# QK projection passes placed among the first attention units, and six late units whose fp16 halves VectorE makes from PSUM

### What is the reference?

```python
# x: [1024 tokens, 512 channels] of one core; 8 heads of 64
x = group_norm(x, 32 groups)
q, k, v = split(x @ w_qkv.T + b)            # 3 x 512 columns
att = softmax((q * s) @ (k * s).T)          # per head 1024 x 1024, s = 64 ** -0.25
y = att @ v
x = x + group_norm(y @ w_out.T + b_out)
# then: linear attention with its own norms, then a quantised feed-forward layer
```

### What was edited?

The QK passes 12 to 15 move behind SC(0), SC(1) and the first three MX; they use the PSUM banks 4 and 5. ScalarE's and VectorE's work is put in the matching order; the low halves of the weight w1 move from VectorE to GpSimd. LO_DVE is gone: GpSimd makes the low half in every unit, but in the units 53, 55, 57, 59, 61 and 63 only its second 512 columns. For the first 512 columns of these units ScalarE writes the fp32 exponents back into PSUM, and VectorE makes the high half (a copy) and the low half (a subtraction) from there; SC of two units later now waits for that before it writes this bank. SC computes its second half first.

```diff
@@ -57,7 +57,7 @@
 
 YT_AT = {54: 0, 55: 1, 56: 2, 58: 3, 59: 4, 60: 5, 63: 6}
 
-LO_DVE = [54, 57, 60, 63]
+HALF_DVE = [53, 55, 57, 59, 61, 63]
 
 BK = [1, 2, 3, 4, 0, 6, 5, 7]
 
@@ -207,10 +207,13 @@
 
         def wait_lo(eng, g):
 
-            if g in LO_DVE:
-                eng.wait_ge(plo_d, LO_DVE.index(g) + 1)
-            else:
-                eng.wait_ge(plo, g + 1 - sum(u < g for u in LO_DVE))
+            eng.wait_ge(plo, g + 1)
+            if g in HALF_DVE:
+                eng.wait_ge(plo_d, HALF_DVE.index(g) + 1)
+
+        def qk_bank(p):
+
+            return p if p < 8 else p % 4 if p < 12 else 4 + p % 2
 
         def tr_bank(h):
 
...
@@ -350,7 +353,13 @@
                 if p % 4 == 0:
                     pe.wait_ge(wp_hi, p // 4 + 1)
                     pe.wait_ge(wpr_lo, p // 4)
-                pe.wait_ge(qk_lo, p - 3 if p >= 12 else p - 7)
+                if p < 12:
+                    pe.wait_ge(qk_lo, p - 7)
+                elif p < 14:
+                    pe.wait_ge(v_lo, 8)
+                    pe.wait_ge(ws_ok, CT)
+                else:
+                    pe.wait_ge(qk_lo, p - 1)
                 for c in range(CT):
                     ins = mm3(dst, wqh[:, w, c, :], wql[:, w, c, :], xh[:, c, half(p % 2)], xl[:, c, half(p % 2)], c == 0, c == CT - 1)
                 ins.then_inc(qk_mm, 1)
...
@@ -451,25 +462,24 @@
 
             pe.wait_ge(f7_in, 2)
             pe.wait_ge(m_row, 1)
-            for p in range(8, 4 * PAIRS):
+            for p in range(8, 12):
                 QK(p)
+                if p == 8:
+
+                    pe.wait_ge(memsets, 4)
+                    pe.wait_ge(sign_ok, 1)
+                    pe.wait_ge(v_lo, 7)
+                    for c in range(CT):
+                        ins = pe.matmul(PS[:, 4, :], cmean[:], wsg[:, c, :], start=c == 0, stop=c == CT - 1)
+                    ins.then_inc(cs_mm, 1)
                 if p == 10:
 
-                    pe.wait_ge(memsets, 4)
                     pe.wait_ge(s_lo, 1)
                     pe.wait_ge(mx_red, MX_AHEAD)
                     for i in range(2):
                         for s in (wsum_h, wsum_l):
                             ins = pe.matmul(PS[:, 6 + i, :], cmean[:], s[:, half(i)], start=s is wsum_h, stop=s is wsum_l)
                     ins.then_inc(cw_mm, 1)
-                if p == 11:
-
-                    pe.wait_ge(memsets, 4)
-                    pe.wait_ge(sign_ok, 1)
-                    pe.wait_ge(v_lo, 8)
-                    for c in range(CT):
-                        ins = pe.matmul(PS[:, 4, :], cmean[:], wsg[:, c, :], start=c == 0, stop=c == CT - 1)
-                    ins.then_inc(cs_mm, 1)
 
             def SC(g):
 
@@ -481,10 +491,12 @@
                 if g == 0:
                     pe.wait_ge(k2_ms, 1)
                 if g < 2:
-                    pe.wait_ge(qk_lo, 4 * PAIRS - 2 + 2 * g)
+                    pe.wait_ge(qk_lo, 10 + 2 * g)
                 if g >= 2:
                     pe.wait_ge(phi, g - 1)
-                for c in range(2):
+                for c in (1, 0):
+                    if c == 0 and g - 2 in HALF_DVE:
+                        pe.wait_ge(plo_d, HALF_DVE.index(g - 2) + 1)
                     kt = slice((2 * kp + c) * P, (2 * kp + c + 1) * P)
                     dst = PS[:, 2 * (g % 2) + c, :]
                     pe.matmul(dst, K1r[:, s1, kt], Q1r[:, s1, half(hf)], start=True, stop=False)
@@ -498,7 +510,7 @@
                     wait_lo(pe, g)
                     if g == 0:
                         pe.wait_ge(v_lo, 8)
-                        pe.wait_ge(ws_ok, CT)
+                        pe.wait_ge(qk_lo, 4 * PAIRS - 1)
                     if kp == 0 and g >= 8:
                         pe.wait_ge(y_ok, g // 4 - 1)
                     if g % 8 == 4 and g // 8 < H - 1:
@@ -529,14 +541,23 @@
                     ins = pe.transpose(PS[:, bank, q * P:(q + 1) * P], y_tok[:, hf * 4 + q, c * P:(c + 1) * P], ident[:])
                 ins.then_inc(yt_mm, 1)
 
-            for g in range(UNITS + 1):
+            SC(0)
+            QK(12)
+            MX(MX_AHEAD)
+            SC(1)
+            QK(13)
+            MX(MX_AHEAD + 1)
+            QK(14)
+            MX(MX_AHEAD + 2)
+            QK(15)
+            for g in range(2, UNITS + 1):
                 x = g + MX_AHEAD
                 if g < UNITS:
                     SC(g)
 
                 if x % 8 == 0 and x // 8 <= H:
                     TR(x // 8 - 1)
-                if x < UNITS:
+                if g >= 3 and x < UNITS:
                     MX(x)
                 if g >= 3:
                     AV(g - 3, 0)
@@ -565,6 +586,7 @@
             AV(UNITS - 1, 0)
             AV(UNITS - 1, 1)
             pe.wait_ge(phi, UNITS)
+            pe.wait_ge(plo_d, len(HALF_DVE))
             for hf in range(HF):
                 OP(1, hf, first3)
             YT(7)
...
@@ -853,33 +875,54 @@
                     act.wait_ge(xl_d, 2)
                     x_off(0)
 
-            for p in range(8, 4 * PAIRS):
-                qk_evac(p)
-                if p == 8:
-                    act.wait_ge(s_sum, 3)
-                    affine(wsum_h, wsum).then_inc(s_hi, 1)
-                elif p in (9, 10):
-                    x_off(p - 8)
-                elif p < 15:
-                    c = p - 11
-                    act.wait_ge(wc_ok, c + 1)
-                    affine(w1h[:, c, :], w_1in[:, c, :]).then_inc(w1_hi, 1)
-
-            for g in range(UNITS):
+            def w1_high(c):
+                act.wait_ge(wc_ok, c + 1)
+                affine(w1h[:, c, :], w_1in[:, c, :]).then_inc(w1_hi, 1)
+
+            def EXPS(g):
                 act.wait_ge(s_mm, g + 1)
                 if g == 0:
-                    act.wait_ge(wpr_lo, PAIRS + 3)
                     act.wait_ge(wv_lo, 2)
                     act.wait_ge(s_lo, 1)
                     act.wait_ge(cw_mm, 1)
                 if g >= 3:
                     wait_lo(act, g - 3)
+                if g in HALF_DVE:
+                    low, high = PS[:, 2 * (g % 2), :], PS[:, 2 * (g % 2) + 1, :]
+                    nc.scalar.activation(low, low, ACT.Exp, bias=LNPS, scale=0.125 / (WS * WS)).then_inc(p32_ps, 1)
+                    nc.scalar.activation(P32[g % 3][:, TH:], high, ACT.Exp, bias=LNPS, scale=0.125 / (WS * WS)).then_inc(p32, 1)
+                    act.wait_ge(av_mm, g - 3)
+                    nc.scalar.activation(Ph[g % 4][:, TH:], high, ACT.Exp, bias=LNPS, scale=0.125 / (WS * WS)).then_inc(phi, 1)
+                    return
                 nc.scalar.activation(P32[g % 3], pair_bank(g % 2), ACT.Exp, bias=LNPS,
                                      scale=0.125 / (WS * WS)).then_inc(p32, 1)
+                if g == 0:
+                    act.wait_ge(wpr_lo, PAIRS + 3)
                 if g >= 4:
                     act.wait_ge(av_mm, g - 3)
                 nc.scalar.activation(Ph[g % 4], pair_bank(g % 2), ACT.Exp, bias=LNPS,
                                      scale=0.125 / (WS * WS)).then_inc(phi, 1)
+
+            qk_evac(8)
+            act.wait_ge(s_sum, 3)
+            affine(wsum_h, wsum).then_inc(s_hi, 1)
+            qk_evac(9)
+            x_off(1)
+            qk_evac(10)
+            x_off(2)
+            qk_evac(11)
+            w1_high(0)
+            w1_high(1)
+            EXPS(0)
+            qk_evac(12)
+            EXPS(1)
+            qk_evac(13)
+            w1_high(2)
+            w1_high(3)
+            qk_evac(14)
+            qk_evac(15)
+            for g in range(2, UNITS):
+                EXPS(g)
             x_off(CT - 1)
             act.wait_ge(yt_mm, 8)
             affine(yTh[:, CT - 1, half(1)], PS[:, 6, :], bias=cols16[:, 8 + CT - 1:8 + CT]).then_inc(yt_hi, 1)
@@ -1029,15 +1072,23 @@
                     w_lo(dst[:, 2 * i:2 * i + 2, :].rearrange("p c o -> p (c o)"), src[:, i * T:(i + 1) * T],
                          hi[:, 2 * i:2 * i + 2, :].rearrange("p c o -> p (c o)"), wr_hi, 2 * n + i + 1, PAIRS - 1 + 2 * n + i)
 
+            def w1_low(c):
+                pool.wait_ge(w1_hi, c + 1)
+                nc.gpsimd.tensor_tensor(w1l[:, c, :], w_1in[:, c, :], w1h[:, c, :], ALU.subtract).then_inc(w1_lo, 1)
+
+            w1_low(0)
+            w1_low(1)
             for g in range(UNITS):
-                if g in LO_DVE:
-                    continue
+                cols = slice(TH, T) if g in HALF_DVE else slice(0, T)
                 if g == 0:
                     pool.wait_ge(cw_mm, 1)
+                if g == 2:
+                    w1_low(2)
+                    w1_low(3)
                 pool.wait_ge(phi, g + 1)
                 if g >= 4:
                     pool.wait_ge(av_mm, g - 3)
-                nc.gpsimd.tensor_tensor(Pl[g % 4], P32[g % 3], Ph[g % 4], ALU.subtract).then_inc(plo, 1)
+                nc.gpsimd.tensor_tensor(Pl[g % 4][:, cols], P32[g % 3][:, cols], Ph[g % 4][:, cols], ALU.subtract).then_inc(plo, 1)
```

(72 more changed lines are left out.)

### What does the profiler show before the change?

One profiled execution on the slowest core, in us unless ns is written; L12 is line 12 of the kernel. 1 busy time (PEld: TensorE's weight loads), 2 busy tenths in 40 slices (PEclk: granted clock), 3 DMA queues, 4 the chain that ended last, 5 costly groups with the idle time before them and its releaser, 6 DMA issues.

```text
span 351.0 us, 7008 instructions; the slowest of 8 cores (348.6 to 351.0 us)
## 1 busy us (share of the span) xinstructions
PE 319.9 (91%) x2928; PEld 178.5 (51%) x2928; DVE 251.2 (72%) x385; ACT 219.5 (63%) x269; POOL 208.1 (59%) x109
## 2 busy tenths in 40 slices
PE   0189999999799999999999999899899999999992
PEld 0134444444246666666666667654465545455551
DVE  1698667758956666666767659705789976998886
ACT  1190577755669999999999999803665431412273
POOL 2169954992279999999999998600142220203155
PEclk9999999999969999999999999999999999999998
DMA  7999590200003030303040100000000000000014
GB/s 171 294 352 317 117 208 4 63 0 0 2 0 76 18 82 13 92 2 92 2 93 2 32 33 2 2 2 0 2 0 2 0 2 2 0 2 0 2 60 179
DMA packets 8303, 20.34 MB, mean 58 GB/s; under 512 B 1616, under 2 KB 2000, under 8 KB 7632
## 3 DMA queue, kind: packets, MB, share of 16 engines
q1 hardware_dynamic: 8272, 19.90, 20.7%
HBM read 11.49 MB, written 2.10 MB: 39 GB/s over the span
## 4 chain that ended last, share of the span: by engine, by line
PE 68%; DVE 12%; issue 8%; POOL 6%; DMA 2%; ACT 2%; SPq 0%; POOLq 0%; DVEq 0%; ACTq 0%
PE PS L327 9%; PE PS L329 9%; PE PS L328 9%; PE PS L417 7%; PE PS L491 5%; PE PS L490 5%; POOL RP L1040 4%; PE PS L512 3%; PE PS L510 3%; PE PS L514 3%; PE PS L367 3%; DMA xn<-in_xT 2%; PE PS L378 2%; POOL x_lo L1040 1%; DVE R L1445 1%
## 5 line engine op out<-in xcount | busy, mean ns | idle before, releaser
L1164 DVE TENSOR_REDUCE mx<-PS 128x1 f32<-128x1024 f32 x64 | 78.3, 1224 | 39.2 <-PE PS L417 39.2
L1040 POOL TENSOR_TENSOR RP<-RP 128x1024 f16<-128x1024 f32 x29 | 61.5, 2135 | 17.4 <-ACT RP L881 17.4
L490 PE MATMUL PS<-R 128*128 128x512 f16 x128 | 49.5, 387 | 1.9 <-DVE R L1150 1.9
L491 PE MATMUL PS<-R 65*128 65x512 f16 x128 | 49.7, 388 | 0.0
L881 ACT ACTIVATE RP<-PS 128x1024 f16<-128x1024 f32 x48 | 49.0, 1020 | 0.0
L877 ACT ACTIVATE RP<-PS 128x1024 f32<-128x1024 f32 x43 | 44.1, 1026 | 7.3 <-PE PS L491 4.2
L510 PE MATMUL PS<-V,RP 128*128 128x65 f16 x384 | 40.3, 193 | 1.2 <-POOL RP L1040 1.2
L512 PE MATMUL PS<-V,RP 128*128 128x64 f16 x384 | 40.3, 195 | 0.0
L417 PE MATMUL PS<-R 128*128 128x512 f16 x128 | 39.5, 390 | 0.9 <-DVE mx L1164 0.9
L514 PE MATMUL PS<-V,RP 128*128 128x65 f16 x384 | 40.2, 192 | 0.0
L510 PEld LDWEIGHTS PS<-V,RP 128*128 128x128 f16 x384 | 35.7, 96 | 7.4 <-POOL RP L1040 2.0
(11 more groups left out here) (226 smaller groups left out, 829.5 us busy)
## 6 DMA issues: line engine op xcount, KB each, us to landing
R<-R SPq DMA_DIRECT2D x48, 128.0 KB, 2.4
R<-in_w SPq DMA_DIRECT2D x1, 2048.0 KB, 20.8
out<-R SPq DMA_DIRECT2D x8, 256.0 KB, 2.1
xn<-in_xT SPq DMA_DIRECT2D x3, 512.0 KB, 8.2
RP<-in_w_pairs SPq DMA_DIRECT2D x3, 512.0 KB, 12.7
RP<-in_w_v SPq DMA_DIRECT2D x1, 1024.0 KB, 12.3
R<-in_w_ffn SPq DMA_DIRECT2D x1, 1024.0 KB, 16.4
R<-in_w_out SPq DMA_DIRECT2D x1, 1024.0 KB, 18.8
```

The costliest lines, as they stand in the source:

```text
L490: pe.matmul(dst, K1r[:, s1, kt], Q1r[:, s1, half(hf)], start=True, stop=False)
L491: ins = pe.matmul(dst, K2r[0:D + 1, s2, kt], Q2r[0:D + 1, s2, half(hf)], start=False, stop=True)
L1040: nc.gpsimd.tensor_tensor(Pl[g % 4], P32[g % 3], Ph[g % 4], ALU.subtract).then_inc(plo, 1)
L1164: vec.tensor_reduce(mx[:, h % 2, tt:tt + 1], PS[:, 6:8, :], AX.XY, ALU.max).then_inc(mx_red, 1)
```

### What were the times without the change?

| | |
|---|---|
| time, median of 3 runs | 352.92 us (352.71 to 353.16) |
| the profiled execution: time, span of its slowest core | 352.86 us, 351.0 us |
| busy: PE, PEld, DVE, ACT, POOL | 319.9, 178.5, 251.2, 219.5, 208.1 us |
| chain that ended last | PE 68%, DVE 12%, issue 8%, POOL 6% |
| spans of the cores | 348.6 to 351.0 us |
| granted TensorE clock, mean of a core | 0.985 to 0.992 |

### What was expected?

The prediction took GpSimd to set the pace from unit 3 to unit 53, at 2.10 us a unit. From 352.9 us it took 4.1 (unit 3 earlier) and 0.3 (late units): 348.5 us, range 346.6 to 350.3.

### What happened to the run time?

New time over old: 0.991, so faster.

| | before | after |
|---|---|---|
| time, median | 353.04 us (352.71 to 353.40, 4 runs) | 349.83 us (349.59 to 350.13, 4 runs) |
| ratio, 95% interval | | 0.991 (0.9894 to 0.9925) |
| profiled execution: time, span of the slowest core | 352.86, 351.0 us | 349.66, 347.9 us |
| spans of the cores | 348.6 to 351.0 us | 346.1 to 347.9 us |
| granted TensorE clock, mean of a core | 0.985 to 0.992 | 0.995 or 0.996 |

The change made the kernel 3.2 us faster. Some lines from the page of after: its span, busy times and slices.

The account below looks back on a forecast made before the run.

Parts of the forecast that it names:

- GpSimd sets the pace from unit 3 to unit 53, so a gain at unit 3 stays: Attention units 3 to 53: GpSimd 2.10 us each, TensorE about 2.03; bringing unit 3 forward moves the whole stage.
- The passes fill TensorE's holes: First attention units: four QK passes, about 2.6 us each, go into TensorE's waits and slow matmuls.
- Unit 3 comes 4.1 us earlier: First units: GpSimd, after four w1 low halves of 2.1 us each, starts unit 3 near 99.0 instead of 103.07 us.
- The terms of the sum: From 80.2 us: four passes (2.6 us each), three MX (0.43), SC(0) and SC(1) (0.86 each); SC(2) at about 94 us.
- The late units gain 0.3 us: Tail from unit 53: at most 1.2 us available; GpSimd's lag shrinks, SC(g+2) waits for VectorE; net gain 0.3 us.
- The way to the slower side: VectorE lags, six score products wait 1 us each, GpSimd's 8.5 us leave 1 us gained; near 358 us, slower 0.04.

Follow-up runs that it names:

- The front of the change alone: The full change with the late units of before, so only QK passes moved and w1 low halves on GpSimd; ratio 0.9896, 348.89 to 349.47 us.

### Why was the prediction right, and where its sum was off?

**The direction and the time.** The forecast was 348.5 us, from 346.6 to 350.3; measured were 349.83 us against 353.04 before (ratio 0.991, 0.9894 to 0.9925). The gain is 3.2 us where 4.4 were forecast. The sum had 0.7 us too much in front and 1.05 us too much at the late units. Some 0.5 us that it did not have, between units 3 and 53 on the profiled core (104.93 us before, 104.42 after), hid a part of that; this was luck.

**The main cause.** The gain lies in the first attention units. Before, VectorE reached the last QK split and the first new row maximum late, because four subtractions for a later layer's weights (1.2 us each) stood ahead of them in its queue. TensorE waited 1.93 us ahead of the scores of unit 1 and 0.69 us ahead of the next scores for row maxima, and then ran at the lower clock level, 0.63 us a matmul instead of 0.38. From the last V eviction to GpSimd's low half of unit 3 it took 34.91 us, and with the change 31.51: 3.40 us. The front of the change alone gave the kernel 0.9896 of the time before, where the whole change gave 0.991; the two intervals overlap, but the late units' loss shows in the steps, below. Moving nothing but the four subtractions to GpSimd gave 2.83 of the 3.40 us (ratio 0.9923); moving the QK passes with the subtractions left on VectorE gave all 3.40. Leaving the subtractions on VectorE but behind the split brought unit 2 as early as moving them away did, though that kernel lost more afterwards (1.0063 of the time before), since a subtraction that ran beside GpSimd's took 3.20 us instead of 1.22. So the cause is the place of the last split and of the first row maximum behind other work in VectorE's queue, and either edit of the front removes it.

**GpSimd sets the pace from unit 3 to unit 53, so a gain at unit 3 stays.** Right for GpSimd: that stretch took 104.63 us before and 104.41 after. For TensorE it was not so before the change. No wait of TensorE for GpSimd stands in the trace of before from 105 to 205 us; the scores came every 2.05 us (unit 4 at 102.60, unit 50 at 197.05), while GpSimd took 2.09 to 2.10 us a unit and fell behind. With the change the scores of unit 4 start 5.05 us earlier (97.55), but GpSimd's low half of unit 3 only 3.40 us earlier. Between 105 and 205 us TensorE's weight loads now wait for GpSimd (us in total, times, the longest):

```profile
PEld PS L522 <- POOL RP L1091: 5.5, 16, 0.6
...
PEld PS L522 <- POOL x_lo L1091: 2.3, 6, 0.8
```

Of the 5.05 us, 4.64 are left at the scores of unit 50 (192.41 against 197.05) and 2.68 at those of unit 63 (219.80 against 222.48).

**The passes fill TensorE's holes.** It works, but it was not the only cure. The prediction named the 1.93 us wait for a split and did not ask why the split was late. The holes had a cause in VectorE's queue, and taking four instructions out of it closed most of them with every pass where it was.

**Unit 3 comes 4.1 us earlier.** Too large by 0.7 us; the mechanism was right here and the size was not. It came 3.40 us earlier, at 99.67 us and not at 99.0. The scores of unit 2 started at 94.49 us and not at 94.0: everything on the profiled core ran 0.24 us later than on the one before (68.16 against 67.92 at V's last eviction), and TensorE waited 0.45 us for the centred weights ahead of the first row maxima, which the sum left out. (The terms of the sum end at 93.6 us, which it rounded to 94.) The last 0.2 us are the sum's rounding behind the scores.

**The late units gain 0.3 us.** Wrong in sign. From unit 53 to the last y (VectorE's last reciprocal of the attention) the time rose from 24.19 to 24.94 us: a loss of 0.75 us. Put alone into the kernel before, the late units made it slower, 1.0043 of its time. The prediction named the wait of the scores for VectorE's two instructions but took it to be outweighed by GpSimd's smaller lag. The weight loads for the scores of units 57 and 61 waited 0.9 us each for VectorE, because a y split of 1.4 us stood ahead of VectorE's half. With the two exchanged and nothing else, the stretch fell to 23.69 us, and the kernel to 0.9883 of before. So the 0.3 us forecast were there (0.5 in fact), and the order in VectorE's queue cost 1.25 us on top.

**The way to the slower side.** It put 1 us on each of six score products, and it had most of the front's gain lost to GpSimd's new work. Only five score products stand behind such a unit, as unit 63 has none behind it. Two of them waited, 0.43 and 0.45 us, and GpSimd still waited 2.63 us for ScalarE after its fourth extra instruction, so that work cost nothing.

**What stays open.** The lower clock and the waits were not taken apart by a run. In two traces, from the start of unit 1's scores to the start of unit 3's exponents 7.06 us passed before and 5.17 us with the four subtractions on GpSimd; the waits in that stretch were 0.69 us in the first and 1.13 us in the second, so the waits do not explain the difference, and an estimate of what the clock took is all of it, about 1.9 us. With 1.67 us less waiting for the split (1.93 - 0.26) that brings ScalarE's unit 3 forward by 3.56 us on those two cores, of which 3.07 reached GpSimd's. Why two of the kernels took another 0.5 us behind the last y is also open.

### What carries over to other kernels?

Ask of a hole in the critical engine (a time in which it waits) what stood in front of the late instruction in its producer's queue; work for a much later stage that is queued there can be moved to an engine that idles, before anything is interleaved; here that cost nothing. Moving it later on the same engine is no substitute if it then runs beside a neighbour that reads the same memory. When a bank that one engine writes is now freed by another that works through a queue in order, put the instruction that frees it ahead of work that has slack. Time each half of a two-part change alone: here the first half alone gave 3.7 us, and the second took 0.75 of it back before the last y.

### What did the runs show of the hardware that I had not expected?

- Subtractions with both inputs in SBUF slow each other when VectorE and GpSimd run them together: VectorE's 1.22 us became 3.20 and GpSimd's 2.13 became 3.11. VectorE's subtraction that reads PSUM and SBUF (512 columns) stayed at 0.69 us beside GpSimd's of 512 columns, which kept 1.16 to 1.19 us.
- TensorE's waits of 1.93 and 0.69 us among the first scores were followed by a granted clock of 0.68 over the next 8 us, and the matmuls took 0.63 us instead of 0.38. I had taken such waits for their own length only; by the estimate above the clock took about 1.9 us more. A wait does not settle it alone: with the subtractions behind the split, four cores waited 2.8 us for a row maximum, and the clock fell on two of them only (0.57 and 0.79 from 97 to 105 us).
- Two of the kernels needed 0.5 us more from the last y to the end (119.30 and 119.36 us against 118.85), with the same instructions there; on the core that was compared the time lies behind VectorE's last instruction in both. Its cause is open.
